# Expert heads with four experts side by side in each product by key, and the negated maxima as a row of the queries

## The chip, the cores and the metric

One Trainium2 chip; the program runs on 8 of its cores, each with the engines PE (TensorE: matmul, with PEld for its weight loads), DVE (VectorE), ACT (ScalarE), POOL (GpSimd) and SP (SyncE, which here only issues DMAs). Every core runs the same instructions on data of its own. The metric is the device time in microseconds (us) of the slowest core, over one launch.

## What is computed

The reference is a small audio tower: windows of 9 tokens pooled with an additive score, then an attention and a feed-forward part in each of four layers. The change touches one part alone, the attention of `_L1_ffn_ref`, four heads (nh) with four experts (ne) each:

```python
sx = jnp.einsum('bsh,ndh->bnsd', x, hl_w) + hl_b[None, :, None, :]
q = jnp.einsum('bnsd,neod->bneso', sx, wq)       # a query for each head and expert
k = jnp.einsum('bnsd,nod->bnso', sx, wk)         # keys and values: one for each head
v = jnp.einsum('bnsd,nod->bnso', sx, wv)
scores = jnp.einsum('bnesd,bntd->bnest', q, k) * d ** 0.5 + causal
att = jax.nn.softmax(scores, axis=-1)
qkv = jnp.einsum('bnest,bntd->bnesd', att, v)
```

A head is 16 wide (HD), the sequence of a core is 744 tokens long (L), in six tiles of 124 (P and NT), and NH = NE = 4. A (tile of queries, tile of keys) pair is called a block here; causality leaves 21 of 36 blocks, and six of the 21 lie on the diagonal and take a mask.

## The kernel before

`build` runs `first_sequences` (half of the tower, for two sequences) and then `own_sequence`, which calls `expert_heads`; that calls `head_attention` (from line 1046), the subject here. Every part is an `nc.Block()`: each engine has its own list of instructions, runs it in order, waits on semaphores by hand, and all engines meet at the end of the block. No scheduler or planner moves anything: the order of the work is the order of the Python loops.

`head_attention` runs over U = 16 units (a unit is one expert of one head). For a unit:

- `make` (L1130 for queries and keys, L1126 for values) multiplies the head's tokens by its weights. Queries and keys come out four times over, 128 rows with zeros between (`_spread`). ACT copies them rounded to fp32r (`copy`, L1227); DVE turns half of the rows into what the rounding left (`fix`, L1260). A product of queries and keys then adds up high and low parts over its 128 rows and stays near fp32.
- `rank` (L1139, mask L1142) computes the scores with a query on each partition, four blocks to a PSUM bank, in six steps. DVE takes the largest of each block (`largest`, L1266), then of each row (`ranked`, L1276), and multiplies an identity by the maxima, half of it on POOL (`diagonals`, L1112).
- `score` computes the same scores again with a key on each partition, in six steps of four blocks: queries by keys (L1155), minus the maxima through a product of a matrix of minus ones and these diagonals (L1156), and the mask (L1158). ACT takes the exponential of each step (L1244) into one of four buffers `weights_by_key`.
- `weigh` (L1170) multiplies by the values. This product is fp32 (two instructions each) and only 32 columns of the array wide, on the column group `32 * (k % 4)`, so key tiles of different groups can run beside one another.
- `take` copies the result out of PSUM (ACT L1234, DVE L1285), `unturn` (L1180) turns it to a token on each partition, and `finish` (L1291, L1293) divides by the row sum.

The loop interleaves two units: in each of the six steps of unit u, PE issues `score(u, i)`, then `weigh` of two steps before, `rank` for unit u + 1, `unturn` of unit u - 1 and one `make` for a later unit. Only the first unit's `rank`, and the `make` of what the first two units need, stand ahead of the loop. `keep` (L404) issues products of no use, which keep PE going in places where it would wait.

In `own_sequence` a block ahead of `expert_heads` clears and loads (POOL memsets L2695 to L2699, SP's loads). It is as long as its longest engine.

## Time and profile before

| what | value |
|---|---|
| runs of the kernel, median (lowest to highest) | 1875.18 us (1872.07 to 1889.71), 3 runs |
| the profiled execution's own time | 1865.75 us |
| its span on the slowest core | 1864.2 us (cores: 1858.5 to 1864.2) |
| PE busy | 1626.3 us, 87% of the span |
| DVE busy | 1103.2 us, 59% |
| ACT busy | 754.3 us, 40% |
| POOL busy | 124.5 us, 7% |
| `head_attention`, by the timeline | 603 to 827.5 us of the span |

A share of busy time is a mean over stages that are bound by different engines; the change lies in one stage, so the rows below are of that stage. "Idle before" says how long an engine stood before the instructions of a row, and what ended the wait. A PE row's duration runs from issue to the end of the write and overlaps that of the next instruction, so costs are better read from the distance between starts or from differences of durations. PEclk is the granted share of TensorE's full clock. A time such as 603.4 is in us from the start of the span.

### The profile page before, as it was taken

The numbers are of one execution on the slowest core, as the hardware profiler recorded it, in microseconds if no ns is written. First come the engines' busy times: TensorE is split into PE (matmuls) and PEld (weight loads), VectorE is DVE, ScalarE is ACT, GpSimd is POOL, SyncE is SP. The second block draws the span as 40 slices with busy tenths as digits, with TensorE's granted clock in tenths as the row PEclk, the third lists the DMA queues.
The fourth block names the chain that finished last, engine by engine and source line by source line (L and its number), as shares of the span: only waits on it lengthen the run. The fifth ranks groups of instructions, "written<-read, shape, count | busy, mean of one in ns | idle before, by whom it ended". The sixth has DMA issues, their size and how long they took to land. (4 is left out here: it accounts for less than half of the span.)

```text
span 1864.2 us, 33988 instructions; the slowest of 8 cores (1858.5 to 1864.2 us)
## 1 busy us (share of the span) xinstructions
PE 1626.3 (87%) x9408; PEld 1171.1 (63%) x9408; DVE 1103.2 (59%) x3667; ACT 754.3 (40%) x1502; POOL 124.5 (7%) x367
## 2 busy tenths in 40 slices
PE   3899998899996899998649989998998999877888
PEld 2576676576675666666436666665665666666755
DVE  3745346645444545435678857966885886444544
ACT  2326532226531333322326645655554554233232
POOL 1110010100010000000011100100100110000200
PEclk9999999999999999999869999999999999899998
DMA  5300000000003100000010031022003103100000
GB/s 150 74 2 1 1 1 1 1 1 1 1 1 119 72 1 1 1 1 1 1 25 10 1 108 34 1 76 66 1 1 115 28 1 108 53 23 12 1 1 3
DMA packets 14461, 51.40 MB, mean 28 GB/s; under 512 B 2344, under 2 KB 7208, under 8 KB 12360
## 3 DMA queue, kind: packets, MB, share of 16 engines
q1 hardware_dynamic: 14280, 49.22, 8.9%
q8 instruction: 85, 1.39, 0.3%
q14 instruction: 96, 0.79, 0.1%
HBM read 43.02 MB, written 0.10 MB: 23 GB/s over the span
## 5 line engine op out<-in xcount | busy, mean ns | idle before, releaser
L2294 PE MATMUL psum<-hidden,tables 128*128 128x372 f32 x1024 | 404.2, 478 | 2.0 <-DVE hidden L2334 2.0
L404 PE MATMUL psum<-nothing_bf,ident_bf 124*124 124x248 bf16 x2409 | 305.3, 288 | 94.2 <-PEq L389 75.1
L404 PEld LDWEIGHTS psum<-nothing_bf,ident_bf 124*124 124x124 bf16 x2409 | 283.9, 147 | 111.4 <-issue 109.9
L2304 ACT ACTIVATE hidden<-psum 128x372 f32<-128x372 f32 x512 | 245.3, 481 | 170.3 <-PE psum L2278 155.8
L2278 PE MATMUL psum<-score_parts,pair_of_keys 128*128 128x372 f32 x512 | 308.7, 607 | 0.0
L2334 DVE SCALAR_TENSOR_TENSOR hidden<-psum,hidden 128x372 f32<-128x372 f32 x512 | 270.4, 540 | 60.6 <-ACT hidden L2304 55.9
L2294 PEld LDWEIGHTS psum<-hidden,tables 128*128 128x128 f32 x1024 | 183.4, 190 | 66.3 <-issue 7.0
L2278 PEld LDWEIGHTS psum<-score_parts,pair_of_keys 128*128 128x128 f32 x512 | 97.0, 190 | 59.8 <-issue 0.6
L398 ACT ACT_TABLE_LOAD x47 | 60.3, 1283 | 126.4 <-PEq L389 126.4
L1723 DVE TENSOR_TENSOR expert_hidden<-expert_hidden,psum 128x372 f32<-128x372 f32 x144 | 71.4, 542 | 50.3 <-ACT expert_hidden L1709 49.9
L1709 ACT ACTIVATE expert_hidden<-psum,weights_sequences 128x372 f32<-128x372 f32 x144 | 72.6, 570 | 44.4 <-PE psum L1653 44.3
L1244 ACT ACTIVATE weights_by_key<-psum 124x496 f32<-124x496 f32 x96 | 51.0, 532 | 84.1 <-PE psum L1158 82.2
L1266 DVE TENSOR_REDUCE block_maxima<-psum 124x4 f32<-124x496 f32 x96 | 54.2, 605 | 34.3 <-PE psum L1139 33.4
L756 DVE TENSOR_REDUCE neg_max_of_part<-psum 124x1 f32<-124x744 f32 (+4 forms) x66 | 42.9, 650 | 49.8 <-PE psum L684 43.7
L1653 PE MATMUL psum<-token_parts,mixture_weight_parts 128*128 128x372 f32 x288 | 70.1, 345 | 2.1 <-PEq L389 2.0
L2073 POOL TENSOR_TENSOR pair_candidates<-best_of_side 124x32 f32<-124x32 f32 (+4 forms) x150 | 27.2, 216 | 603.9 <-DVE best_of_side L2038 603.9
L825 ACT ACTIVATE probs<-psum,neg_max_of_part 124x744 f32<-124x744 f32 (+4 forms) x66 | 43.1, 654 | 49.0 <-DVE neg_max_of_part L757 42.7
L1170 PE MATMUL psum<-weights_by_key,expert_values 124*32 124x248 f32 (+2 forms) x384 | 61.6, 356 | 0.8 <-ACT picked_kv L1234 0.8
L1653 PEld LDWEIGHTS psum<-token_parts,mixture_weight_parts 128*128 128x128 f32 x288 | 48.5, 188 | 21.6 <-issue 21.6
L1155 PE MATMUL psum<-head_queries,head_keys 128*124 128x248 f32 (+3 forms) x160 | 58.3, 374 | 2.5 <-POOL max_diagonals L1112 2.5
L817 ACT ACTIVATE probs_t_of_part<-psum 124x496 f32<-124x496 f32 (+1 forms) x66 | 32.6, 494 | 61.4 <-PE psum L695 61.4
L1671 PE MATMUL psum<-expert_hidden,weights_sequences 128*64 128x372 f32 x288 | 53.8, 490 | 0.5 <-DVE expert_hidden L1723 0.5
(505 smaller groups left out, 2598.0 us busy)
## 6 DMA issues: line engine op xcount, KB each, us to landing
tables<-in_tables SPq DMA_DIRECT2D x10, 2048.0 KB, 16.6
windows<-in_x SPq DMA_DIRECT2D x12, 504.0 KB
score_parts<-score_parts SPq DMA_DIRECT2D x64, 93.0 KB, 2.2
key_head_weights<-in_head_weights SPq DMA_DIRECT2D x10, 288.0 KB, 16.8
layer_weights<-in_layers SPq DMA_DIRECT2D x5, 480.0 KB, 4.8
tables<-in_pack_late SPq DMA_DIRECT2D x1, 1872.0 KB, 10.1
weights_own<-in_pack_own SPq DMA_DIRECT2D x1, 1692.0 KB, 13.6
weights_heads<-in_pack_heads SPq DMA_DIRECT2D x1, 1352.0 KB, 7.7
```

The source lines that it names most:

```text
L398: act.preload_act_table(func)
L404: pe.matmul(self.bank(bank)[0:P, 0:2 * P], self.identb[:, :], self.still[:, :], start=True, stop=True)
L1155: pe.matmul(out, KS(u)[:, tile(k)], QS(u)[:, P * t:P * (t + m)], start=True, stop=False)
L1170: last = pe.matmul(OT(h)[at:at + 32, P * (t - 4 * h):P * (t - 4 * h + m)], V(u)[:, k, :], PB(g)[:, c:c + m * P], start=first, stop=(k + 4 ...
L1266: dve.tensor_reduce(BM(u)[:, 4 * i:4 * i + blocks_of(i)], S(g)[0:P, 0:blocks_of(i) * P].rearrange("p (b c) -> p b c", c=P), AX.X, ALU.max)\
L1653: last = pe.matmul(U(n), wt, src[:, cols(h)], start=(k == 0), stop=(k == 1))
L1709: act.activation(G(n), U(n), ACT.Gelu, bias=hidden_bias(e, c)).then_inc(s["hidden_act"], 1)
L1723: dve.tensor_tensor(G(n), G(n), B(n // 2), ALU.mult).then_inc(s["hidden_used"], 1)
L2278: pe.matmul(Z(n), self.PICK[:, 128 * (c % 8):128 * (c % 8) + 128], self.SPLIT[:, u, c // 8, 0:width(u)], start=True, stop=True).then_inc(s ...
L2294: pe.matmul(KV(u), self.TABLES[u // 2][:, 128 * c:128 * c + 128], PK(m), start=(c == 0), stop=(c == NC - 1)).then_inc(s["pv_ready"], 1)
L2304: act.activation(E(n), Z(n), ACT.Exp).then_inc(s["exp_ready"], 1)
L2334: dve.scalar_tensor_tensor(PK(n), Z(n), 0.0, E(n), ALU.is_gt, ALU.mult).then_inc(s["picked"], 1)
```

## The change

`head_attention` is rewritten around the head, not the expert.

- Queries and keys take 64 rows (4 x 16, `TERMS`) and not 128; two experts' queries come out of one product (a `q` job). Rows 64 to 127 of both are zero, but for row 64: ones in the keys, and in the queries zero while the maxima are looked for, and the negated maxima after that. This row replaces the diagonals and the product by minus ones.
- `score(B)` does one block of a head for all four experts: one product of 4 x 124 = 496 columns, whose moving operand steps over the four experts' queries; a block on the diagonal adds one mask product over `four_identities`, 496 columns too. A head has 21 such slots.
- `weigh(n, t)` is done once for each query tile, over t + 1 products of 496 columns; its probabilities sit in 12 buffers, laid over tiles that are free in this stage (`hidden`, `probs_t`, `probs`).
- All that makes a head ready is a list of 32 jobs (2 `k`, 4 `q`, 1 `v`, 24 `rank`, 1 `turn`) on a ring of three PSUM banks. The first head's 32 jobs run ahead of the loop, the others' in the first 18 of the 21 slots of the head before.
- `turn` takes the row maxima of four experts in six reductions, transposes them on PE and negates them on DVE; SP then writes them to row 64 by a DMA. SP also clears the row ahead of each head.
- The block ahead clears rows 64 to 127 of keys (POOL) and queries (DVE), and builds `four_identities`.

```diff
-HEAD = (NE + 1) * 128 + 32
+TERMS = 4 * HD
+HEAD = NE * TERMS + TERMS + 1 + HD + 1
...
+        q4 = [np.tile(i["L1_ffn_wq"][n, e].T, (1, 4)) for e in range(NE)]
+        k4, v, one = np.tile(i["L1_ffn_wk"][n].T, (1, 4)), i["L1_ffn_wv"][n].T, np.zeros((HD, 1), np.float32)
+        own = np.zeros((D + 1, HEAD), np.float32)
+        own[HD * n:HD * n + HD] = cat([*q4, k4, one, v, one], 1)
+        own[D, [NE * TERMS + TERMS, HEAD - 1]] = 1.0
...
+        GROUPS = [[(3, 0, 4)], [(2, 0, 3), (0, 0, 1)], [(5, 0, 4)], [(5, 4, 2), (1, 0, 2)], [(4, 0, 4)], [(4, 4, 1)]]
+        size = [sum(m for _, _, m in g) for g in GROUPS]
+        PLACES = {3: (0, 4), 2: (4, 7), 0: (7, 8), 5: (8, 14), 1: (14, 16), 4: (16, 21)}
+        BLOCKS = [(t, k) for t in range(NT) for k in range(t + 1)]
+        NB = len(BLOCKS)
+        last_of = [t * (t + 3) // 2 for t in range(NT)]
+        def jobs_of(n):
+            q = lambda pair, h: ("q", n, pair, h)
+            r = lambda e: [("rank", n, e, g) for g in range(6)]
+            r0 = r(0)
+            return [("k", n, 0, 0), ("k", n, 0, 1), q(0, 0), q(0, 1), ("v", n, 0, 0), *r0[:2], q(1, 0), *r0[2:4], q(1, 1), *r0[4:],
+                    *r(1), *r(2), *r(3), ("turn", n, 0, 0)]
+        order = [j for n in range(NH) for j in jobs_of(n)]
+        index = {j: i for i, j in enumerate(order)}
+        per_head = len(order) // NH
+        SPAN = 18
...
+        def jobs_at(B):
+            n, b = divmod(B, NB)
+            if n + 1 >= NH or b >= SPAN:
+                return []
+            a, e = (-(-per_head * c // SPAN) for c in (b, b + 1))
+            return list(range(per_head * (n + 1) + a, per_head * (n + 1) + e))
+        weighed_at = {NB * n + last_of[t] + 2: (n, t) for n in range(NH) for t in range(NT)}
+        unturned_at = {NB * n + last_of[t] + 4: (n, t) for n in range(NH) for t in range(NT)}
...
+            @block.sync
+            def _(sp):
+                def clear(n):
+                    if n >= 2:
+                        sp.wait_ge(s["pair_scores_ready"], NB * (n - 1))
+                    sp.dma_start(self.QS[TERMS:K1, n % 2].bitcast(F32).rearrange("o e (t q) -> o (e t) q", q=P), self.zeros)\
+                      .then_inc(s[f"rows_cleared_{n % 2}"], 16)
+                def place(n):
+                    sp.wait_ge(s["jobs_done"], index[("turn", n, 0, 0)] + 1)
+                    sp.dma_start(self.QS[TERMS:K1, n % 2].bitcast(F32).rearrange("o e (t q) -> o (e t) q", q=P),
+                                 self.MXT[:, n % 2].bitcast(F32)).then_inc(s["maxima_placed"], 16)
...
+                    if kind == "rank" and (a, h) == (0, 0):
+                        pe.wait_ge(s["jobs_done"], index[("q", n, 0, 1)] + 1)
+                        pe.wait_ge(s[f"rows_cleared_{n % 2}"], 16 * (n // 2 + 1))
+                    elif j >= 3:
+                        pe.wait_ge(s["jobs_done"], j - 2)
+                    B = ring(j)
+                    if kind == "q":
...
+                    elif kind == "turn":
+                        pe.wait_ge(s["max_ready"], NT * (n + 1))
+                        last = pe.transpose(B[0:NE * NT, 0:P], MX(n).rearrange("p e t -> p (e t)"), self.w("ident")[0:P, 0:P])
                     else:
+                        c = 0
+                        for t, k, m in GROUPS[h]:
+                            diagonal = k + m - 1 == t
+                            last = pe.matmul(B[0:P, c:c + m * P], QS(n, a)[:, tile(t)], KS(n)[:, P * k:P * (k + m)],
+                                             start=True, stop=not diagonal)
+                            if diagonal:
+                                last = pe.matmul(B[0:P, c + (m - 1) * P:c + m * P], self.identb[:, :], self.laterb[:, :],
+                                                 start=False, stop=True)
...
+                def score(B):
+                    n, (t, k) = B // NB, BLOCKS[B % NB]
+                    if B >= 2:
+                        pe.wait_ge(s["probs_ready"], B - 1)
+                    if B % NB == 0:
+                        pe.wait_ge(s["maxima_placed"], 16 * (n + 1))
+                    last = pe.matmul(by_expert(T(B)[0:P, 0:W4]), KS(n)[:, tile(k)], self.QS[:, n % 2, :, tile(t)], start=True, stop=(k != t))
+                    if k == t:
+                        last = pe.matmul(T(B)[0:P, 0:W4], self.laterb[:, :], self.ident4[:, :], start=False, stop=True)
...
+                def weigh(n, t):
+                    at = NB * n + last_of[t] - t
+                    pe.wait_ge(s["probs_ready"], at + t + 1)
+                    if tile_no(n, t) >= 2:
+                        pe.wait_ge(s["copied_a"], tile_no(n, t) - 1)
+                    for k in range(t + 1):
+                        g = 32 * (k % 4)
+                        last = pe.matmul(O(n, t)[g:g + 32, 0:W4], V(n)[:, k, :], PB(at + k), start=(k < 4), stop=(k + 4 > t),
+                                         skip_group_check=True)
...
+                for j in range(per_head):
+                    job(j)
+                    if order[j][0] == "rank":
+                        self.keep(pe, 0.22, 2)
+                self.keep(pe, 2.2, 2)
+                for B in range(SLOTS):
+                    if B < NB * NH:
+                        score(B)
+                    if B in weighed_at:
+                        weigh(*weighed_at[B])
+                    if B in unturned_at:
+                        unturn(*unturned_at[B])
+                    for j in jobs_at(B):
+                        job(j)
...
+                    for e in range(2):
+                        act.activation(QS(n, 2 * a + e)[0:TERMS, half(h)], ring(j)[TERMS * e:TERMS * (e + 1), 0:HALF], ACT.Copy)\
                            .then_inc(s["first_part"], 1)
...
+                    elif kind == "turn":
+                        dve.wait_ge(s["jobs_done"], j)
+                        for t in range(NT):
+                            lo, hi = PLACES[t]
+                            dve.tensor_reduce(MX(n)[:, :, t:t + 1], BM(n)[:, :, lo:hi], AX.X, ALU.max).then_inc(s["max_ready"], 1)
+                        dve.wait_ge(s["jobs_ready"], j + 1)
+                        dve.tensor_scalar(self.MXT[:, n % 2], B[0:NE * NT, 0:P], -1.0, None, ALU.mult).then_inc(s["jobs_done"], 1)
...
-        t.minus = t.sb("minus_ones", [P, P], F32R)
+        t.zeros = t.sb("zero_rows", [NE * NT, P])
+        t.ident4 = t.sb("four_identities", [P, NE * P], BF16)
+        t.QS = t.sb("head_queries", [128, 2, NE, L], F32R)
+        t.KS = t.sb("head_keys", [128, 2, L], F32R)
...
-                link(pool.memset(t.minus.bitcast(F32), -1.0))
+                link(pool.memset(t.zeros, 0.0))
...
+                link(pool.memset(t.KS[D:128].bitcast(F32), 0.0))
+            @block.vector
+            def _(dve):
+                dve.tensor_copy(t.ident4.rearrange("p (e q) -> p e q", e=NE), t.w("ident")[0:P, 0:P].unsqueeze(1).broadcast_to((P, NE, P)))\
+                   .then_inc(s["step_dve"], 1)
+                dve.memset(t.QS[D:128].bitcast(F32), 0.0).then_inc(s["step_dve"], 1)
...
+        t.MXT = t.sb("maxima_turned", [NE * NT, 2, P], F32R)
+        pieces = [t.GBF[0:P, NE * P * i:NE * P * (i + 1)] for i in range(6)] + \
+                 [t.PT.rearrange("p a l -> p (a l)")[0:P, NE * P * i:NE * P * (i + 1)] for i in range(4)] + \
+                 [t.PR.rearrange("p a l -> p (a l)")[:, NE * P * i:NE * P * (i + 1)] for i in range(2)]
+        t.PB = pieces
```


Where the instructions stand now. PE, in the middle of a head, before: the end of one of an expert's six steps, and all of the next (L1155 and L1156 the scores and the maxima, L1170 by values, L1139 and L1142 the next expert's `rank`, L1130 `make`, L1180 `unturn`).

```order
L1139 MATMUL psum<-head_keys,head_queries 124x496
L1139 MATMUL psum<-head_keys,head_queries 124x124
L1142 MATMUL psum<-later_bf,ident_bf 124x124
L1155 MATMUL psum<-head_queries,head_keys 124x372
L1156 MATMUL psum<-max_diagonals,minus_ones 124x372
L1155 MATMUL psum<-head_queries,head_keys 124x124
L1156 MATMUL psum<-max_diagonals,minus_ones 124x124
L1158 MATMUL psum<-ident_bf,later_bf 124x124
L1170 MATMUL psum<-weights_by_key,expert_values 32x248 x2
L1180 MATMUL psum<-weights_shared,picked_kv 124x17 x6
L1130 MATMUL psum<-head_tokens,weights_heads 128x372
```

The same place after: slots 15 and 16 of a head (L1162 and L1165 are `rank`, L1176 and L1178 `score`, L1188 `weigh`; `probs` and `hidden` are buffers of probabilities).

```order
L1176 MATMUL psum<-head_queries,head_keys 124x496
L1162 MATMUL psum<-head_keys,head_queries 124x496
L1162 MATMUL psum<-head_keys,head_queries 124x248
L1165 MATMUL psum<-later_bf,ident_bf 124x124
L1162 MATMUL psum<-head_keys,head_queries 124x248
L1165 MATMUL psum<-later_bf,ident_bf 124x124
L1176 MATMUL psum<-head_queries,head_keys 124x496
L1188 MATMUL psum<-probs,expert_values 32x496 x2
L1188 MATMUL psum<-hidden,expert_values 32x496 x3
L1162 MATMUL psum<-head_keys,head_queries 124x496
L1162 MATMUL psum<-head_keys,head_queries 124x124
L1165 MATMUL psum<-later_bf,ident_bf 124x124
```

A slot now holds one product for the scores of four experts, where a step held up to three pairs of products for one expert, and the by-value products stand together, five in a row at this place.

PE at the border of two heads, after: L1157 is the transpose of the maxima, in slot 17, and L1151 the first job of slot 0 of the next head. Before, there was no border: L1156's operand came from DVE and POOL.

```order
L1176 MATMUL psum<-head_queries,head_keys 124x496
L1157 MATMUL psum<-weights_shared,row_maxima 24x124
L1176 MATMUL psum<-head_queries,head_keys 124x496
L1198 MATMUL psum<-weights_shared,picked_kv 124x17 x4
L1176 MATMUL psum<-head_queries,head_keys 124x496 x2
L1178 MATMUL psum<-four_identities,later_bf 124x496
L1176 MATMUL psum<-head_queries,head_keys 124x496
L1178 MATMUL psum<-four_identities,later_bf 124x496
L1151 MATMUL psum<-head_tokens,weights_heads 65x372 x2
L1176 MATMUL psum<-head_queries,head_keys 124x496
```

Between L1157 and the next head's first score (the last L1176 ahead of L1151, which waits for the DMA of the maxima) stand the scores of slots 18 to 20 and one `unturn`.

DVE ahead of the loop, after (L1288 fixes queries, L1264 the largest of each block, L1275 of each row, L1277 the negation). Before, the six L1266 reductions of one expert stood there.

```order
L1288 SCALAR_TENSOR_TENSOR head_queries<-head_queries,weights_shared,psum 64x372 x2
L1264 TENSOR_REDUCE block_maxima<-psum 124x4
L1264 TENSOR_REDUCE block_maxima<-psum 124x1
L1264 TENSOR_REDUCE block_maxima<-psum 124x4 x5
L1264 TENSOR_REDUCE block_maxima<-psum 124x1
L1264 TENSOR_REDUCE block_maxima<-psum 124x4 x5
L1264 TENSOR_REDUCE block_maxima<-psum 124x1
L1264 TENSOR_REDUCE block_maxima<-psum 124x4 x5
L1264 TENSOR_REDUCE block_maxima<-psum 124x1
L1275 TENSOR_REDUCE row_maxima<-block_maxima 124x4 x6
L1277 TENSOR_SCALAR maxima_turned<-psum 24x124
```

## Rows read from the trace of the kernel before

**Rows 1.** The stage in four windows: start:end, length, PE PEld DVE ACT POOL busy, PEclk, DMA.
```profile
603.00:615.70 12.70, 8.08 (x41) 5.77 (x42) 7.80 (x20) 4.30 (x8) 0.86 (x1) 0.90 0.93 329
615.70:620.70 5.00, 5.00 (x23) 4.60 (x24) 1.75 (x3) 1.17 (x2) 0.00 (x0) 0.57 0.00 0
620.70:811.20 190.50, 186.95 (x1229) 128.55 (x1228) 93.37 (x270) 69.45 (x137) 16.45 (x15) 1.00 0.00 1
811.20:827.50 16.30, 13.53 (x102) 9.21 (x101) 2.19 (x8) 5.00 (x10) 0.30 (x1) 1.00 0.00 1
```

**Rows 2.** Costliest groups of the stage, shapes apart, 603 to 828 us.
```profile
L1266 DVE TENSOR_REDUCE block_maxima<-psum 124x4 f32<-124x496 f32 x80 | 51.1, 671 | 34.3 <-PE psum L1139 33.4 <-PE psum L1142 0.7
L1244 ACT ACTIVATE weights_by_key<-psum 124x496 f32<-124x496 f32 x80 | 46.7, 583 | 74.5 <-PE psum L1158 72.6
L1170 PE MATMUL psum<-weights_by_key,expert_values 124*32 124x248 f32 x192 | 37.8, 380 | 0.0
L1130 PE MATMUL psum<-head_tokens,weights_heads 128*128 128x372 f32 x80 | 33.6, 510 | 1.1 <-PEq L389 1.1
...
L1260 DVE SCALAR_TENSOR_TENSOR head_queries<-head_queries,weights_shared,psum 128x372 fp32r<-128x372 f32 x32 | 19.2, 601 | 38.8 <-ACT head_queries L1227 38.7
...
L1170 PE MATMUL psum<-weights_by_key,expert_values 124*32 124x496 f32 x32 | 16.3, 590 | 0.8 <-ACT picked_kv L1234 0.8
...
L1227 ACT ACTIVATE head_queries<-psum 128x372 fp32r<-128x372 f32 x32 | 15.4, 480 | 43.0 <-PE psum L1130 42.6 <-issue 0.3
...
L1276 DVE TENSOR_REDUCE row_maxima<-block_maxima 124x1 f32<-124x6 f32 x16 | 2.4, 149 | 0.0
```

**Rows 3.** What PE waited for in the stage: us, times, longest us.
```profile
PE psum L1155 <- POOL max_diagonals L1112: 2.5, 1, 2.5
PE psum L1139 <- DVE block_maxima L1266: 1.5, 2, 1.2
```

**Rows 4.** Timeline within one expert: start us, us, engine, line, out<-in, count.
```profile
703.95 0.61 PE L1170 MATMUL psum<-weights_by_key,expert_values 124*32 124x248 f32 x4
...
704.49 1.67 PE L1180 MATMUL psum<-weights_shared,picked_kv 32*124 32x17 f32 x12
...
709.24 1.49 PE L1126 MATMUL psum<-weights_heads,head_tokens 128*124 128x32 f32 x12
...
710.87 0.39 PE L1156 MATMUL psum<-max_diagonals,minus_ones 124*124 124x496 f32 x1
...
711.10 0.22 PE L1158 MATMUL psum<-ident_bf,later_bf 124*124 124x124 bf16 x1
```

**Rows 5.** Timeline of PE, two products by values on 32 columns each, and four.
```profile
1784.65 0.41 PE L715 MATMUL psum<-probs_t_of_part,head_values 124*32 124x124 f32 x4
...
1787.06 0.42 PE L715 MATMUL psum<-probs_t_of_part,head_values 124*32 124x124 f32 x8
```

**Rows 6.** Timeline: first scores, and those of the last expert.
```profile
604.54 0.48 ACT L1227 ACTIVATE head_queries<-psum 128x372 fp32r<-128x372 f32 x1
...
615.70 0.74 PE L1155 MATMUL psum<-head_queries,head_keys 128*124 128x496 f32 x1 [2.54 <-POOL max_diagonals L1112]
...
813.82 0.49 PE L1155 MATMUL psum<-head_queries,head_keys 128*124 128x496 f32 x1
```

**Rows 7.** Timeline of the stage's tail, and of its end.
```profile
822.91 1.01 PE L1170 MATMUL psum<-weights_by_key,expert_values 124*32 124x124 f32 x12
...
824.08 0.58 ACT L1234 ACTIVATE picked_kv<-psum 128x496 f32<-128x496 f32 x1 [0.67 <-PE psum L1170]
...
827.06 0.26 DVE L1293 TENSOR_TENSOR probs_t_of_part<-psum,row_sum_of_part 124x96 f32<-124x96 f32 x1
```

**Rows 8.** Timeline: memsets ahead of the stage, and the next block's start.
```profile
590.68 0.71 POOL L2699 MEMSET head_tokens<- 64x744 f32 x1
...
593.08 0.86 DVE L447 BATCH_NORM_STATS2 tile_statistics_of_part<-h 124x6 f32<-124x64 f32 x6 [7.05 <-PEq L389]
```

**Rows 9.** DMA issues of the page: KB each, us to landing.
```profile
score_parts<-score_parts SPq DMA_DIRECT2D x64, 93.0 KB, 2.2
```

More of the change, by code:

```diff
@@ L1107, in head_attention @@
         rows = lambda t: 32 * min(4, t + 1)
[L1108 to L1116 removed]
+        by_expert = lambda a: a.rearrange("p (e q) -> p e q", e=NE)
@@ L1181, in unturn @@
+                def unturn(n, t):
+                    pe.wait_ge(s["copied_a"], tile_no(n, t) + 1)
+                    if t == 0 and n >= 1:
+                        pe.wait_ge(s["out_done"], n)
+                    for e in range(NE):
+                        c = OW * (NE * t + e)
+                        last = pe.matmul(OUT[0:P, c:c + OW], OTS(n, t)[0:rows(t), P * e:P * e + P], self.w("four_eyes1")[0:rows(t), :],
                                          start=True, stop=True)
@@ L1325, in add @@
+                for j in range(per_head):
+                    job(j)
+                for B in range(SLOTS):
+                    for j in jobs_at(B):
+                        job(j)
+                    if B in unturned_at and unturned_at[B][1] == NT - 1:
+                        finish(unturned_at[B][0])
     def add(self, dst, a, b):
```

332 lines of the change are left out of this document (99 added, 233 removed).

## Prediction

> **What bounds the kernel now.** I read the windows over the stage first, then the costliest groups with shapes apart, PE's own waits, the timeline of one expert, and the stage's two ends. The columns of [rows 1] are start and end, length, busy time of PE, PEld, DVE, ACT and POOL, granted clock, DMA share and GB/s. In the long middle window PE is busy 186.95 of 190.50 us at full clock; DVE has 93.37, ACT 69.45. PE waits for others only twice: 2.5 us for the first expert's diagonals and 1.5 us for the maxima [rows 3]. So the stage is PE's time, and what counts is how long PE needs for a head, what it waits for in the new order, and how long it takes until the first score. One expert takes (813.82 - 615.70) / 15 = 13.2 us [rows 6], a head 52.8.
>
> **What PE's instructions cost.** A by-value product is two instructions; that of 248 columns has 380 ns, that of 496 has 590 [rows 2]: 248 columns more cost 210 ns, so 496 columns take 2 x 0.42 = 0.84 us of streaming, and the rest (0.17) is a delay that the next instruction covers. A 496-column product of rounded operands goes from 710.87 to the next start at 711.10: 0.23 us [rows 4]. `make` on 372 columns: two instructions of 0.31 streaming, 0.62. Twelve instructions of `unturn` take 1.57 us up to their last weight load, 0.13 each; the values' twelve take 1.49 [rows 4].
>
> By these prices one expert costs now: scores, maxima and masks 48 blocks of 124 columns, 12 x 0.23 = 2.8; by values 3.0 (six steps whose longest column group has 496, 248, 372, 372, 248 and, beside the fifth, 124 columns) and five hand-overs of 0.15, 3.7; `rank` 27 blocks, 1.6; two query products 1.24; a quarter of the keys and values 0.7; `unturn` 1.6. Sum 11.6 of the measured 13.2. The other 1.6 us, 6.4 a head, are weight loads that 124 columns don't cover and restarts after a semaphore.
>
> **A head after the change**, by the same prices:
> - scores: 21 products and 6 masks of 496 columns, 27 x 0.23 = 6.2 (11.0 now; the product by minus ones is gone, the masks are wider);
> - by values: tiles 0 to 3 need one round over the four column groups, tiles 4 and 5 two: 8 x 0.84 = 6.7, with six hand-overs 7.6 (14.8 now);
> - `rank`: 6.5 as now;
> - queries 4 x 0.62 (8 now), keys 2 x 0.62, values 1.5: 5.2 (7.8 now);
> - `unturn`, 24 products as now: 6.3; the transpose 0.3.
>
> Together 32.1. The unexplained part goes with the count of small instructions and hand-overs; PE has 197 instructions a head where it had 349, and some 65 hand-overs for 88, so I take 4.5 of the 6.4: 36.6 us.
>
> The by-value term rests on four groups running beside one another. Two products of 248 columns in different groups end 0.61 us after the first start [rows 4], one alone would be 0.42 + 0.17; and four products of 124 columns take 0.42 us where two take 0.41 [rows 5]. So four beside one another cost as one, at 124 columns; at 496 no row has four. The Trainium skill, "TensorE: Matmul & The Clock Gate", section "What overlaps and what doesn't", says that matmuls start and end strictly in program order. By that rule the second half of each product would hold back the next group; [rows 5] speak against it, since eight instructions in turn would show more than 0.42. What it would cost is a rival below, priced from rows.
>
> **Do the others keep up?** DVE, per head: 20 reductions of 671 ns, 4 of some 280, 8 query fixes and 2 key fixes of 600 [rows 2], values, six small reductions and the division some 2: 22.5 us. ACT: 21 exponentials of 583 ns, 6 copies of 580, 8 query and 2 key copies of 480: 20.5 us. A fix of 64 rows is taken at the price of 128, since the columns stay 372. Both fit under 36.6, also slot by slot: a slot without by-value work and `unturn` has 0.3 us of score and 1.8 jobs, near 1.2 us for PE, and 1.8 x 0.67 = 1.2 for DVE, with three banks between them.
>
> **What is late next: the border of heads.** In slot 17 the transpose waits for the last two reductions (0.67 + 0.28) and the six small ones (149 ns each for one expert [rows 2], with four outputs 0.17, 1.0 in all); PE has some 0.3 us of its own then: a wait of 1.7 us, and all that PE has queued stands behind it: slots 18 to 20. From the transpose to the next head's first score: 0.3 + 0.2, negation 0.3, the DMA 2.2 from issue to landing (a larger one; [rows 9]), 0.2: 3.2 us. PE covers it with one `unturn` (1.05) and three scores at ACT's pace (0.6 each): 2.8. So the border costs 1.7 + 0.4 and some clock: the one long wait of now, 2.54 us, left 5 us at clock 0.57 [rows 1, 6]. A DMA that writes 24 pieces into one partition is in no row: from 1.5 (less than any row) to 4 us (twice the row), I take 2.2. A steady head: 36.6 + 2.1 + 0.3 = 39 us, range 36 to 45.
>
> **Ahead of the loop** all 32 jobs of head 0 run alone. ACT's first copy comes at 604.54 [rows 6]: two keys (to 606.3 on DVE), two query products (four fixes, to 608.9), values 9.2, then DVE's 22.5 us with two more query jobs whose round trips (PE 0.6, ACT 1.0) are half covered: the last block maximum near 628.0. Then the small reductions 1.0 and the 3.2 us to the first score: 632.3, where it is 615.70 now, 16.6 later. PE's fillers between the jobs are shorter than DVE's reductions and cost nothing.
>
> **The last head** has no jobs. Slots with by-value work or `unturn` (11 of 21) sum to 18.7 us on PE, the other ten run at ACT's 0.65: 25.2. Behind its last score come the exponential, two rounds of by-value products, copy, `unturn` and division, 0.8 + 1.85 + 1.0 + 1.1 + 1.2 = 6.0 (the like now takes 4.4, from 822.91 to 827.3 [rows 7]). 31.2 us.
>
> **The block ahead.** Its longest engine now lets the next block begin at 593.08 [rows 8]; POOL ends 0.7 us or more before. POOL gains 1488 columns, twice 0.71 [rows 8]; DVE gains a memset of 5952 columns. No row has such a memset on DVE; at POOL's rate it is 5.7 us, at the rate of DVE's reductions (496 in 0.67) 8.0, at nothing if hidden. From 586.8, behind the identities (0.6), it ends near 593.3: 0.6 us later than now; ends 0 and 2.5. The smaller weight load (half the columns) is off the path.
>
> **Sum.** First score 632.3; three heads, the first without its predecessor's tail: 3 x 39 - 3 = 114; last head 31.2: 777.5. The stage ends at 827.3 now: 49.8 less, with 0.6 ahead 49.2. On the profiled execution's own 1865.75 us that is 1816.6; the runs' median lies 9.4 above it, at 1875.18, so 1826.0. A measurement of this kernel tells about 1% (19 us) from no change.
>
> **Rivals.**
> - A, hand-overs: the new wait on every job (the bank of three jobs ago), ACT copies behind exponentials and the borders cost more than counted, and a head takes 46 us. For it: PE waits now for nothing, so no row shows how it does when others are near its pace. Against: DVE and ACT have 40% to spare. 3 x 7 = 21 us more: 1847.
> - B, by-value products in strict order: tiles 0 to 5 take 2, 3, 4, 5, 6 and 7 halves of 0.42 for 16: 11.3 for 6.7 us a head, 18 more: 1844. [Rows 4, 5] speak against it. The skill's page named above would give this time.
> - C, better than counted: small instructions were the whole unexplained part and borders are covered; 35 us a head and 630 for the first score: 1812.
> - D, slower: with PE no longer full, its clock falls to the lower level in the stage. What scales with the clock is some 31 us a head, 124 in all; the gain of 49 is eaten where 124 x (1/c - 1) = 49, c = 0.72. At 0.57, as in the 5 us behind the wait [rows 1], it is 94 more: 1920. Against: only one wait in the stage is long enough now; three borders of 2 us are short beside 39 us of work, and fillers stand ahead.
> - E, that it does not do what it says: the order shows one product a slot, so only the size is open.
>
> **How the numbers follow.** Forecast 0.63, A 0.18, B 0.04, C 0.12, D 0.03. The forecast alone holds 1814 to 1842; the DMA's and memset's bounds lie within that. Range 1806 to 1849, which takes in most of A, B and C. Faster by over 1% (below 1856): 0.94; within 1%: 0.04 (A at its worst, 50 us a head); slower: 0.02.
>
> **What would show it.** First score 28.9 us after the stage begins; heads 39 us apart by their first scores; PE idle 2 us at each border, ended by DVE and the DMA; the by-value products of tile 3 in 1.0 us; DVE near 92 and ACT near 82 us in the stage; clock above 0.95. A head above 43 us, tile 3 near 2.2 us, or a clock below 0.9 makes the forecast wrong.

## The result, and the profile after

The changed kernel takes 1847.57 us, the median of four executions (1842.19 to 1852.57), where four of the kernel before beside them have a median of 1873.71. The ratio is 0.9863, with a 95% interval of 0.9843 to 0.9884: 26 us less, where 49 were forecast. The same kernel run a second time (e0 below) gives 0.9849 (0.9826 to 0.9873).

The two profiled executions can't be subtracted. That of before lies 9.4 us under its kernel's median, that of after 4.9 us above. What can be compared is the stage, core by core. From the first product of the heads to their last division it takes 224.1 us before and 187.2 after (medians over the eight cores), so the stage alone gave 37 of the 50 us forecast for it.

Windows over the stage of the changed kernel on core 5: the way to the first score, then head by head up to the last (columns as in [rows 1]):

```profile
601.00:631.00 30.00, 24.55 (x149) 18.16 (x149) 20.29 (x42) 6.04 (x11) 0.00 (x0) 0.88 0.15 46
631.00:665.80 34.80, 32.60 (x179) 20.85 (x180) 20.56 (x42) 19.44 (x36) 0.00 (x0) 0.96 0.00 1
665.80:711.00 45.20, 40.67 (x199) 24.56 (x198) 21.62 (x44) 20.17 (x38) 0.00 (x0) 0.84 0.00 1
711.00:753.00 42.00, 37.26 (x199) 22.67 (x198) 21.43 (x44) 20.06 (x37) 0.00 (x0) 0.91 0.01 2
753.00:786.00 33.00, 28.54 (x142) 13.86 (x141) 2.35 (x6) 15.23 (x28) 0.00 (x0) 0.86 0.01 1
```

PE, DVE and ACT together are as forecast in what they do: PE's instructions per head fell from 349 by the prediction's count (339 in the trace, in which a few are missing) to 199 (197 by the prediction's count), DVE is busy 86 and ACT 81 us over these windows. What differs is the seventh column. [Rows 1] had 1.00 through 207 of 224 us; here no window has it. The second and third head are the same 199 instructions as each other, and take 45.2 and 42.0 us, where the first takes 34.8 for 179.

What PE waited for, 598 to 815 us, same core (us, times, longest; rows on L409 are fillers):

```profile
PE psum L1157 <- DVE row_maxima L1275: 5.9, 4, 1.7
...
PE psum L1198 <- DVE probs_t_of_part L1296: 3.8, 2, 1.9
...
PE psum L1162 <- DVE head_queries L1288: 2.4, 2, 1.3
PE psum L1176 <- ACT hidden L1249: 2.3, 3, 0.9
```

The first row is the forecast wait of the transpose, 1.5 us each time. The second is in no step of the prediction. L1198 is `unturn` of the next head's first tile; it reuses the PSUM bank that `finish` reads in the division by the row sums (L1296), and must wait until that is done. Against [rows 3], where three waits of 4 us in all stood in the whole stage (the prediction calls them two), these four rows have 14.4. On seven of the eight cores there is one more, ahead of the first head's first `rank`, of 2.9 to 6.8 us; on core 4 (600 to 800 us):

```profile
PE psum L1162 <- DMA head_queries<-zero_rows: 4.8, 1, 4.8
```

That is the first of the small DMAs that clear the row of the maxima. Core 4's DMA engines while it is under way, 600 to 630 us in 40 slices, busy tenths and GB/s:

```profile
DMA  9949997999879994000000000000000000000000
GB/s 328 250 148 365 439 328 240 437 415 426 381 302 377 419 394 165 16 0 0 0 0 0 0 0 0 0 0 0 0 0 0 0 0 0 0 0 22 0 0 0
```

It is issued at 603.3, into the loads of later weights, of which some 3 MB are still to come by these rates (an estimate: 11 slices of 0.75 us at some 350 GB/s), and PE goes on at 612.9, when these are through (16 busy slices from 600).

The timeline of PE around that wait:

```profile
678.43 1.03 PE L1188 MATMUL psum<-probs,expert_values 124*32 124x496 f32 x4
681.37 1.00 PE L1198 MATMUL psum<-weights_shared,picked_kv 32*124 32x17 f32 x8 [1.91 <-DVE probs_t_of_part L1296]
...
685.57 1.83 PE L1198 MATMUL psum<-weights_shared,picked_kv 64*124 64x17 f32 x8
...
688.76 1.88 PE L1188 MATMUL psum<-hidden,expert_values 124*32 124x496 f32 x6
```

Eight products of `unturn` have 1.00 us at 681.37 and 1.83 us at 685.57. The windows of the same piece say why:

```profile
656.00:661.00 5.00, 4.56 (x27) 2.17 (x25) 3.14 (x6) 2.63 (x5) 0.00 (x0) 1.00 0.01 3
661.00:663.50 2.50, 1.57 (x10) 1.54 (x11) 0.96 (x8) 0.88 (x2) 0.00 (x0) 0.84 0.00 0
663.50:672.50 9.00, 8.75 (x28) 3.66 (x28) 1.20 (x2) 4.06 (x8) 0.00 (x0) 0.66 0.01 3
672.50:680.00 7.50, 6.92 (x39) 3.98 (x37) 4.99 (x9) 4.80 (x11) 0.00 (x0) 1.00 0.00 1
680.00:683.30 3.30, 1.94 (x14) 1.78 (x14) 1.49 (x4) 0.47 (x2) 0.00 (x0) 0.98 0.00 0
683.30:693.00 9.70, 9.70 (x33) 5.97 (x32) 4.30 (x8) 3.33 (x7) 0.00 (x0) 0.50 0.01 3
```

PE waits 1.4 us for the maxima (at 661.9) and runs on at a mean of 0.66, which is 6.7 us at the lower level and the rest at full clock; it waits 1.9 us for the division and then has 9.7 us at 0.50, the lower level, 1.2 GHz. In those windows PE is busy all the time, so they look full. Together they cost 9.0 x 0.34 + 9.7 x 0.5 = 7.9 us, more than twice the 3.3 us of the two waits themselves. Without them the second head would have 37.3 us in place of 45.2.

The length of a wait does not settle what follows. At the next border the waits are the same (1.4 us at 707.5, 1.9 at 726.2) and the lower level lasts some 3.4 us behind each; behind the third border's wait (1.7 us at 749.6) it lasts 6.7:

```profile
662.80:669.50 6.70, 6.45 (x19) 3.22 (x22) 0.60 (x1) 3.03 (x6) 0.00 (x0) 0.50 0.01 4
710.60:713.90 3.30, 3.30 (x7) 1.55 (x7) 0.24 (x1) 1.06 (x2) 0.00 (x0) 0.50 0.03 9
727.60:731.00 3.40, 3.40 (x12) 2.04 (x9) 1.35 (x2) 0.99 (x2) 0.00 (x0) 0.50 0.00 0
751.50:758.20 6.70, 5.95 (x19) 1.67 (x17) 0.00 (x0) 2.56 (x5) 0.00 (x0) 0.50 0.01 2
```

The Trainium skill, "TensorE: Matmul & The Clock Gate", section "A second HAM failure mode: psum-queue depth-cycling", tells of a kernel in which short idles between groups of matmuls let the clock go back and forth between the two levels; the windows above agree, with waits of 1.4 and 1.9 us.

Why the division is late shows on DVE's own timeline:

```profile
677.70 0.68 DVE L1264 TENSOR_REDUCE block_maxima<-psum 124x4 f32<-124x496 f32 x1 [0.86 <-PE psum L1165]
679.01 1.21 DVE L1288 SCALAR_TENSOR_TENSOR head_queries<-head_queries,weights_shared,psum 64x372 fp32r<-64x372 f32 x2 [0.63 <-ACT head_queries L1232]
680.25 0.31 DVE L1294 RECIPROCAL stat_of_part<-psum 124x24 f32<-124x24 f32 x1
680.66 0.56 DVE L1296 TENSOR_TENSOR probs_t_of_part<-psum,stat_of_part 124x384 f32<-124x384 f32 x1
```

In its program the jobs of the slot come ahead of `finish`. So the division stands behind two query fixes (1.21 us) and DVE's wait for ACT's copy (0.63).

Three more rows settle terms of the prediction: the one by-value product of a tile 0 (two instructions, one column group), the by-value products of a whole tile 3 (eight instructions, four column groups), and the memset that moved to DVE:

```profile
673.09 1.02 PE L1188 MATMUL psum<-probs_t_of_part,expert_values 124*32 124x496 f32 x2
...
780.13 1.04 PE L1188 MATMUL psum<-probs_t_of_part,expert_values 124*32 124x496 f32 x8 [1.03 <-ACT probs L1249]
...
583.03 5.02 DVE L2693 MEMSET head_queries<- 64x5952 f32 x1 [1.30 <-issue]
```

### The profile page after: what moved, and what is told of

It is laid out like the page before. It is cut to its first block and busy times, and to the rows that moved or that the text cites. A ratio compares the mean times of both kernels' runs of the same rounds, so it can differ in the third digit from the quotient of the medians.

```text
span 1850.9 us, 32452 instructions; the slowest of 8 cores (1825.3 to 1850.9 us)
## 1 busy us (share of the span) xinstructions
PE 1605.3 (87%) x8876; PEld 1138.0 (61%) x8876; DVE 1091.0 (59%) x3545; ACT 757.1 (41%) x1494; POOL 108.2 (6%) x352
## 5 line engine op out<-in xcount | busy, mean ns | idle before, releaser
L409 PE MATMUL psum<-nothing_bf,ident_bf 124*124 124x248 bf16 x2477 | 320.1, 290 | 93.9 <-PEq L394 74.2
L409 PEld LDWEIGHTS psum<-nothing_bf,ident_bf 124*124 124x124 bf16 x2477 | 293.9, 148 | 113.3 <-issue 111.0
L1264 DVE TENSOR_REDUCE block_maxima<-psum 124x4 f32<-124x496 f32 x96 | 53.9, 605 | 33.5 <-PE psum L1165 22.2
L1655 PE MATMUL psum<-expert_hidden,weights_sequences 128*64 128x372 f32 x288 | 57.9, 521 | 0.5 <-DVE expert_hidden L1707 0.5
L1162 PE MATMUL psum<-head_keys,head_queries 128*124 128x496 f32 (+3 forms) x128 | 46.0, 415 | 6.9 <-DMA head_queries<-zero_rows 4.8
L685 PE MATMUL psum<-picked_kv,attention_queries 128*124 128x512 f32 (+6 forms) x128 | 46.3, 465 | 4.2 <-PEq L394 4.2
L1176 PE MATMUL psum<-head_queries,head_keys 128*124 128x496 f32 x84 | 44.3, 546 | 3.8 <-DMA head_queries<-maxima_turned 3.0
```

The source lines that it names most:

```text
L409: pe.matmul(self.bank(bank)[0:P, 0:2 * P], self.identb[:, :], self.still[:, :], start=True, stop=True)
L685: last = pe.matmul(S(g)[0:P, a:e], qT[:, P * t:P * t + P], kT[:, a:e], start=True, stop=not (causal and e > first))
L1264: dve.tensor_reduce(BM(n)[:, a, 4 * h:4 * h + size[h]], B[0:P, 0:size[h] * P].rearrange("p (b c) -> p b c", c=P), AX.X, ALU.max).then_inc( ...
L1655: pe.matmul(O(h)[D * c:D * c + D], out_w(e, c), G(n), start=(e == 0 and c == 1), stop=(e == experts - 1), skip_group_check=True).then_inc( ...
```

## The experiments

All stand beside runs of the kernel before, whose medians in the three sessions were 1874.4, 1872.9 and 1872.5. "Stage" is the median over the cores, from the first product to the last division; "clock" the median over the cores of the granted clock in it (0.98 before). For e2 the clock is that of cores 4 to 7.

| kernel | time, us | ratio (95%) | stage, us | clock |
|---|---|---|---|---|
| after, again (e0) | 1846.47 | 0.9849 (0.9826 to 0.9873) | 185.1 | 0.89 |
| e1 division first, turning job one slot later | 1829.89 | 0.976 (0.9736 to 0.9784) | 178.5 | 0.90 |
| e2 fillers in both waits | 1849.72 | none | 175.3 | 0.95 |
| e3 no border at all | 1816.53 | 0.9695 (0.9677 to 0.9713) | 163.3 | 0.95 |
| e4 division first, jobs and turning earlier | 1825.01 | 0.9772 (0.9724 to 0.9821) | 168.5 | 0.95 |
| e5 e4 with a filler at the border | 1823.51 | 0.9745 (0.9727 to 0.9762) | 166.6 | 0.96 |
| e6 division first | 1828.15 | 0.978 (0.9746 to 0.9815) | 176.9 | 0.90 |
| e7 e5 with fillers ahead of the loop | 1825.12 | 0.9738 (0.9717 to 0.9759) | 168.6 | 0.96 |
| e8 after without the first two clears | 1840.58 | 0.9825 (0.9799 to 0.9851) | 183.7 | 0.89 |
| e9 e5 without the first two clears | 1818.57 | 0.9713 (0.9696 to 0.9731) | 166.8 | 0.96 |

**e0: the changed kernel again.** No edit.

> The changed kernel unaltered, once more. Both theories: the stage of the expert heads (first product to last division) takes 184 to 194 us on every core, 224 before. The clock theory: half-clock windows stand again behind the waits of 1.5 to 2 us in the stage, about 50 us of them on a core. If the stretches at clock 0.81 ahead of the stage (cores 0 to 3 of the first profile) belong to the change, they are here again, and the ratio is 0.986; if they were of that one execution, they are absent or elsewhere, and the slowest core ends nearer to the others.

The profile of after had long stretches at a granted clock of 0.80 on four cores, in blocks that the change doesn't touch. Core 2 in the profile of after, and the like piece in that of before:

```profile
44.00:206.00 162.00, 154.00 (x813) 106.63 (x811) 88.13 (x224) 60.91 (x112) 10.62 (x13) 0.80 0.09 22
```
```profile
44.00:190.00 146.00, 134.31 (x811) 92.86 (x810) 87.72 (x224) 59.23 (x110) 10.70 (x13) 0.98 0.10 25
```

In e0 no core has such a stretch, and the time is the same within 1.1 us. So these 16 us are of that single execution and explain nothing. The stage repeats: 185.1 us, clock 0.89, which is some 40 us at the lower level, for the 50 expected (the window of core 3):

```profile
600.00:784.00 184.00, 162.94 (x860) 99.26 (x860) 85.51 (x176) 80.88 (x149) 0.00 (x0) 0.89 0.03 10
```

**e1: the division first, and the transpose's job one slot later.** Both waits addressed by order alone.

```diff
+                    if B in unturned_at and unturned_at[B][1] == NT - 1:
+                        finish(unturned_at[B][0])
                     for j in jobs_at(B):
                         job(j)
...
+            if n + 1 < NH and b == SPAN:
+                return [per_head * (n + 1) + per_head - 1]
```

> Only two places in the order change: DVE divides the finished head ahead of the jobs of its slot, not behind them, and the transposing job of the maxima stands in slot 18, behind that slot's unturn, not in slot 17. Wait theory (PE loses the waits themselves): two waits of 1.9 us and three of 1.5 go, some 8 us less than the changed kernel. Clock theory (the waits also drop the clock behind them): 8 us and about half of the lower-clock time, 15 to 25 us less in the stage, whose clock rises from 0.88 to above 0.95. If neither matters, no difference.

1829.89 us. The transpose waits less (2.7 us for 5.9), but the maxima's DMA starts later and its wait grows (core 5):

```profile
PE psum L1178 <- DMA head_queries<-maxima_turned: 6.7, 4, 2.1
PE psum L1159 <- DVE row_maxima L1277: 2.7, 4, 1.4
```

One wait was turned into another. The stage is 6.6 us shorter than in e0 and its clock 0.90, where the clock theory had 15 to 25 us and above 0.95; the wait theory's 8 us were nearer. Which half of the edit had given the 17 us of the time stayed open, hence e6.

**e6: the division first, nothing else.** The first two lines of e1's diff.

> The changed kernel with one of e1's two moves alone: DVE divides the finished head ahead of the jobs of its slot. The waits ahead of the transpose (1.5 us) stay. Wait theory: two waits of 1.9 us go, 3 to 4 us less. Clock theory: 4 us and the two half-clock windows of up to 10 us behind them, 8 to 12 us less in the stage (187 to 177).

1828.15 us, and the stage 8 us shorter. The wait for the division is gone and the one for the row maxima stays. The same eight and six instructions as above, now at the upper level (core 5):

```profile
682.08 1.03 PE L1198 MATMUL psum<-weights_shared,picked_kv 32*124 32x17 f32 x8
...
685.20 1.04 PE L1198 MATMUL psum<-weights_shared,picked_kv 64*124 64x17 f32 x8
...
686.98 1.03 PE L1188 MATMUL psum<-hidden,expert_values 124*32 124x496 f32 x6
```

So moving a 0.9 us operation by one place on DVE gives 18 us of the time against e0 by the medians, 13 by the two ratios, with two waits of up to 1.9 us removed: 4 us of waiting. Of the 8 us of the stage 4 are the waits; the other 4 are the clock (0.885 to 0.905 by the medians over the cores). The rest of the time came from the slowest core, which lies nearer to the others than in e0. The second half of e1 gave nothing.

**e2: both waits filled.** Order as in the changed kernel. PE does useless products in the two waits, so the data come as late as before and only PE's idleness is gone: this tells the clock's share from that of the waits.

```diff
+                        self.keep(pe, 1.5, (0, 1, 7)[j % 3])
                         pe.wait_ge(s["max_ready"]...)
...
+                            pe.wait_ge(s["jobs_done"], j - 2)
+                            self.keep(pe, 1.7, (0, 1, 7)[j % 3])
                         pe.wait_ge(s["out_done"]...)
```

> The order of the changed kernel, with products of no use on PE in front of the two kinds of wait (1.5 us ahead of the transpose, 1.7 us ahead of the first unturn of a head). Wait theory: nothing is gained, PE still can't go on until DVE is done (0, or 1 to 3 us more where the fill is longer than the wait). Clock theory: the clock in the stage rises above 0.95 and the stage gets 10 to 20 us shorter with the same data waits.

The time is no verdict: 1849.72 as the median, but the four executions lie between 1827.82 and 1864.92, and in the profiled one cores 0 to 3 have stretches at 0.8 as above. The stage on the cores without them is one: 174.0, 176.7, 174.0 and 173.9 us, for 185.1 (all eight: 175.3). The second head, same jobs, with 28 more (useless) instructions of PE (core 4):

```profile
669.00:707.00 38.00, 36.79 (x227) 23.89 (x225) 21.44 (x44) 19.98 (x37) 0.00 (x0) 1.00 0.01 2
```

38 us at 1.00 where it was 45.2 at 0.84. About 11 us of the stage (10 by the medians over all cores) were the clock and not the waits. More work made PE faster.

**e3: no border.** Leaves out a part of the computation: the transpose of the maxima, their negation and the DMA that places them; the exponent is scaled by 0.01 instead. The clearing DMAs stay, and PE still waits for them. It bounds what a perfect border would be worth.

> Leaves out the maxima's last step: no transposing job, no negation and no DMA of the maxima (the row stays zero), and the exponent's scale is 0.01 for 4 so that the exponentials stay finite; every other instruction stands. Wait theory: three borders of 2 us and 3 us ahead of the first score go, 9 us less than the changed kernel. Clock theory: 9 us and the lower clock behind the borders, 15 to 20 us less; the waits for the division remain with the half-clock windows behind them.

1816.53 us, the stage 163.3. By their first exponentials the heads are 32.1, 35.6 and 35.6 us apart on core 5, where the changed kernel has 34.7, 45.2 and 42.1. Windows of the second and third:

```profile
656.00:692.00 36.00, 33.93 (x205) 21.04 (x198) 20.95 (x38) 20.43 (x38) 0.00 (x0) 1.00 0.01 2
692.00:728.00 36.00, 33.91 (x202) 21.04 (x198) 20.69 (x38) 20.03 (x38) 0.00 (x0) 1.00 0.01 1
```

That is the prediction's 36.6 for a head without its border, 1 us less, at full clock. The border with all that follows from it costs 30 us of the time against e0, and 22 of the stage. Part of this is not the border's own: with PE never held up there, the two waits for the division shrink to 1.1 us together. The last head, from its first exponential to the last division, has 27.6 us at full clock (core 5), where the changed kernel has 31.0 at 0.86:

```profile
733.00:760.70 27.70, 23.44 (x135) 11.73 (x134) 1.73 (x4) 15.01 (x28) 0.00 (x0) 1.00 0.00 1
```

**e4: division first, and the maxima ready early.** The 31 jobs go into slots 0 to 15, the turning job alone into slot 17, so that DVE is done with the row maxima before PE asks.

```diff
-            if n + 1 >= NH or b >= SPAN:
+            if n + 1 < NH and b == SPAN - 1:
+                return [per_head * (n + 1) + per_head - 1]
+            if n + 1 >= NH or b >= SPAN - 2:
                 return []
-            a, e = (-(-per_head * c // SPAN) for c in (b, b + 1))
+            a, e = (-(-(per_head - 1) * c // (SPAN - 2)) for c in (b, b + 1))
```

> The division ahead of the jobs of its slot, as in e1; the 31 jobs of the next head in slots 0 to 15, and the transposing job of the maxima alone in slot 17, so that DVE has slot 16 for the last reductions and the DMA has slots 18 to 20 to land. Both the waits of 1.5 to 1.9 us and the DMA waits of 2.0 us that e1 kept should fall below 0.8 us. Wait theory: some 10 us less than the changed kernel in the stage (187 to 177). Clock theory: below e1's 177 to 180, near 168 to 172, with few half-clock windows between the first score and the last head.

1825.01 us, the stage 168.5. The wait for the row maxima is left once, ahead of the loop, and the DMA is mostly covered (core 5; on four of the eight cores its longest wait is still 2.0 to 2.3 us, above the 0.8 expected):

```profile
PE psum L1178 <- DMA head_queries<-maxima_turned: 2.6, 4, 0.7
PE psum L1159 <- DVE row_maxima L1277: 1.4, 1, 1.4
```

**e5: e4 with 0.9 us of fillers ahead of each later head's first score.**

```diff
+                        if B:
+                            self.keep(pe, 0.9, 2 + B % 2)
```

> e4 with 0.9 us of products of no use ahead of each later head's first score. Wait theory: as e4, or up to 0.9 us a head slower. Clock theory: if e4 still shows half-clock windows behind the borders, 2 to 5 us less than e4; if it shows none, up to 1 us more.

1823.51 us, stage 166.6 (166.0 to 170.2 over the cores, narrower than in any kernel above that leaves nothing out). The third head, border included, has 36.1 us from first exponential to first exponential on every core, for the 39 forecast. Against e4 the difference is 1.5 us and within what these runs tell apart; against the changed kernel it is 23 us.

**e7: e5 with fillers ahead of the loop too**, 6.2 us in the block ahead, 2.6 and 0.9 between the first head's jobs.

> e5 with products of no use at two more places: 6.2 us in the block ahead, where PE idles 7.5 us for the memsets and loads, and 2.6 and 0.9 us among the first head's jobs. Wait theory: nothing. Clock theory: the block's end to the first product takes 10.2 to 10.5 us on every core, not up to 12.9, and the first exponential comes 29 to 30 us after the first product and not 31 to 34: 3 to 6 us less than e5.

1825.12 us, and the stage 168.6: nothing gained over e5. From the end of the block ahead to the first product it takes 10.9 us for 12.9 (medians), but on three cores the block itself ended 2.3 us later. The first exponential comes 31.2 us after the first product (31.4 in e5), though the clock between the two is 0.91 to 0.95 on the eight cores, for 0.83 to 0.89 in e5. The clock is not what delays the first head; that theory fell.

**e8: the changed kernel without the first two clears.** What delays it was then looked for in the waits of each core. The two DMAs are not needed: the memset of the block ahead has set these rows to zero.

```diff
-                clear(0)
-                clear(1)
...
-                        pe.wait_ge(s[f"rows_cleared_{n % 2}"], 16 * (n // 2 + 1))
+                        if n >= 2:
+                            pe.wait_ge(s[f"rows_cleared_{n % 2}"], 16 * (n // 2))
```

> The changed kernel without the first two DMAs that clear row 64 of the queries: the memset of the block ahead has set these rows to zero already, so nothing else changes (the clears of heads 2 and 3 stay). In the repeated run of the changed kernel, six of eight cores wait 2.2 to 4.5 us for the first of these DMAs ahead of the first rank product (4.8 us on one core of the first profile); the two cores without the wait have their first exponential 30.8 us after the first product, the others 31.9 to 33.9. Theory (the small DMA stands behind the weights that the block ahead began to load, and holds up the first head's jobs): the wait is gone on all cores, the first exponential comes 30.5 to 31.3 us after the first product everywhere (median 32.2 before), the stage is 1 to 2 us shorter (183.5 of 185.1), the time 1844 to 1847, so within what can be measured. Rival (the wait only hides one for DVE's first query fixes, which ends as late): the first exponential stays at 32 us and the stage at 185.

The wait is gone on all cores, and the first exponential comes 27.8 to 30.8 us after the first product (median 30.8), for 30.8 to 33.9 in e0. The stage is 1.4 us shorter by the medians. What remains ahead of the first score on core 4 is DVE's:

```profile
PE psum L1161 <- DVE head_queries L1287: 2.0, 2, 1.0
PE psum L1156 <- DVE row_maxima L1274: 1.4, 1, 1.4
```

The time fell by 6 us, more than the 0 to 3 expected. The intervals of the two ratios overlap, so the time shows nothing here. Five of the eight cores now have the same stage within 0.1 us (183.6 to 183.7); in e0 two cores without the wait had 183.9 and two with a wait of 2.5 us 183.8. So the wait, 2.2 to 4.5 us long in e0, costs the median stage 1.4 us, and the rest of it only hides other waiting.

**e9: e5 without them.** The same edit on e5.

> The best version so far (division first, jobs and turning earlier, 0.9 us of fillers at each later border) without the first two clearing DMAs. Theory: the stage has 166 us on every core (now 166.0 to 170.2, the longer ones on the four cores with the wait of 2.3 to 3.0 us), the slowest core is nearer the median, and the time 1820 to 1823 us. Rival (no effect of the DMA): stage median 166.6 with the same spread, time 1823.5.

1818.57 us (1814.92 to 1822.77): the lowest time of a kernel that leaves nothing out, 28 us under the changed one and 2.9% under that of before. Against e5 the intervals of the ratios overlap and the median stage is the same. Seven cores have a stage of 166.6 to 167.0, one 163.1; in e5 three of the four cores with the wait had 169.8 to 170.2, the fourth 166.0.

## Why the prediction was right and wrong

The direction and the range held (1847.57 in 1806 to 1849), and so did the count of PE's work; the gain was little more than half of the one forecast, 26 to 28 for 49 us. That the range held is in part luck: the time lies 1.4 us inside it and outside the 1814 to 1842 that the forecast alone held, in the room given to rivals A and B. B is refuted, and of A's causes only the dear borders came, dear by the clock and not by hand-overs. Of the three signs that were to make the forecast wrong, two came: a head above 43 us (45.2) and a clock below 0.9 (0.89). The steps that failed are the clock behind short waits, put at 0.3 us a border, and the wait for the division and the clearing DMA, both put at nothing. Step by step:

- **PE's products and hand-overs: right.** Tile 3 by values, eight instructions on four column groups, takes 1.04 us for the 1.0 forecast, and two instructions on one group take 1.02; so four groups run side by side, and rival B with its strict order is refuted. The head without its border, 36.6 forecast, has 35.6 in e3.
- **DVE and ACT: right.** 86 and 81 us for 92 and 82; neither sets the pace inside a head. Rival A, slow hand-overs, has a head time near the measured one (46 for 45.2 and 42.0), but not its hand-overs as the cause: e2 keeps every one of them and has 38.
- **The border, "1.7 + 0.4 and some clock": the wait right, the clock mis-sized.** The transpose waits 1.5 us (1.7). The DMA lands 2.2 us after its issue in most cases and at most 3.1 (2.2) and is covered in the later borders of core 5, not wholly in all of them on core 4 (3.4 us in three waits). But the step put 0.3 us on the clock, by the reason that only one wait in the stage was long enough and that three borders of 2 us are short beside 39 us of work. That reason fell: waits of 1.4 to 1.9 us, too, are followed by 3.4 to 9.7 us at the lower level. Over the stage (1 - 0.89) x 185 = 20 us went to the clock, where [rows 1] have 12.7 x 0.10 + 5.0 x 0.43 = 3.4 and the prediction put 0.9 for three borders.
- **The division: missed.** No step saw that `unturn` of the next head waits for `finish`, nor that on DVE `finish` is queued behind two fixes. The prediction asks what PE has queued behind a wait; the same had to be asked of DVE ahead of it. It is dear for its size: e6, which moves the division alone, gives 8 us of the stage; e4, which also makes the maxima ready early, 17.
- **The first score: a DMA missed.** 32.4 us after the first product (33.2 to the first exponential, less 0.8), for 28.9. The step counted the DVE and ACT work of the first head, and that is nearly right: without the wait it is 27.0 to 30.0 (e8, median 30.0), so the DMA explains 2.4 of the 3.5 us, or 1.4 against e0. It did not price the clearing DMA at all, though [rows 1] show the DMA engines 0.93 busy in that window. Rivals and sum had only the DMA of the maxima, which falls into idle queues.
- **The last head: right in size, by luck.** 32 us for 31.2, but at a clock of 0.86. At full clock it has 28.4 (e3: 27.6, and 0.8 to its first exponential), so the step was nearly 3 us too dear and the clock made up for it.
- **The block ahead: nearly.** The memset takes 5.02 us (5.7), but begins later than assumed; the block ends 1.1 us later than before (0.6).
- **Clock above 0.95, or the forecast is wrong: wrong by this test.** The stage has 0.89, under the bound of 0.9. Rival D had this cause, but priced for a fall that lasts (slower at 1920); what happened lies between it and the forecast.

The balance, on medians: the stage gave 39 us (e0; 37 in the first profile), the block ahead took 1, the way from its end to the first product 2 (12.9 us for 10.7, at a clock of 0.63 for 0.82), and the blocks behind the stage 5 (1037.0 to 1041.8 us). The median core went from about 1863 to 1831 us. The 5 us are the lower clock again, in code that the change doesn't touch. The same piece of a block some 590 us behind the stage, before (core 1) and in e0 (core 3):

```profile
1414.60:1431.00 16.40, 12.72 (x101) 8.88 (x100) 8.19 (x27) 6.06 (x16) 0.00 (x0) 1.00 0.31 110
```
```profile
1371.60:1391.00 19.40, 15.54 (x100) 10.69 (x99) 8.27 (x27) 5.96 (x16) 0.00 (x0) 0.82 0.08 23
```

PE has two waits here in both kernels, of 1.7 and 1.4 us before and of 1.7 and 1.7 us after, and only after does the clock fall. Why is open.

The median core gained 32 us, the time 26 to 28: the difference lies in the metric, the slowest core: in seven executions of the kernel before the slowest core is 4.5 to 15.2 us behind the median one (median 8.5), in four of e0 9.9 to 17.8 (median 13.7). In e0's profile that is core 5, whose last window in the stage runs at 0.66, and core 3's, with the same program, at 0.86:

```profile
762.00:804.00 42.00, 37.60 (x154) 19.57 (x155) 4.06 (x9) 15.95 (x30) 0.00 (x0) 0.66 0.00 1
```
```profile
752.00:785.00 33.00, 28.54 (x141) 13.84 (x142) 2.20 (x6) 15.30 (x29) 0.00 (x0) 0.86 0.00 1
```

Why the same waits bring more of the lower level on one core than on another was not tested. Where the waits are gone, so is most of this: in five executions of e9 the slowest core is 4.6 to 7.8 us behind.

## What to carry to other kernels

When a change takes enough work off PE that others can make it wait at all, price each new wait at two to three times its length or more, since the engine can come back at the lower clock and looks full while it does (here 8 us of the stage for 4 us of waiting in e6, and 11.2 us for the 3.3 us of two waits in one head); look for the lower clock in windows, not in the list of waits. Then go through what the other engines, and the DMA queues, have in hand ahead of whatever ends the wait: an order that cost nothing while PE was full may be a dear line of the new kernel, and 12 KB of zeros behind some 3 MB of weights held PE up for 2.9 to 6.8 us on seven of eight cores, of which their removal gave back 1.4 us in the median stage. Where eight cores run one program and the slowest counts, such waits are paid at the rate of the unluckiest core.

## What was not expected of the hardware

- A wait of PE of 1.9 us was followed by 9.7 us at a granted clock of 0.50, one of 1.4 us by 9 us at a mean of 0.66, in a stretch where PE was 90% busy in all; the same waits one head later were followed by only some 3.4 us at 0.50 each. 1.5 and 1.7 us of useless products in their place kept 38 us at 1.00.
- Single executions have stretches of 160 us at a granted clock of 0.80, on the cores of one die, in code that runs at 0.98 otherwise: 16 us for such a core.
- Eight matmuls of 496 columns on four column groups ended 1.04 us after the first began, where the two of a product on one group alone took 1.02.
- A DMA of 24 pieces into one partition lands 2.2 us after its issue with idle queues, at most 3.1 (the maxima, eight cores of after); behind the weights PE could go on only 9.6 us after the issue (the zeros, core 4, 603.3 to 612.9).
